# Fills of the splat stage collected at every sixth slot, ternary weights made once, softmax and store of the expert stages moved, score banks 3 + 3 to 4 + 2

### What does this kernel compute?

```python
x = L0_attn_a_query                      # (4, 512, 256), float32
x = x + attention_16_heads_of_128(layernorm(x))
x = x + ternary_ffn(layernorm(x))        # _L0_ffn
x = x + differential_attention(layernorm(x))
x = x + ternary_ffn(layernorm(x))        # the same weights
x = x + splat_attention(layernorm(x))    # 16 heads of 16, two softmaxes a head
x = x + mixture_of_experts(layernorm(x))
x = x + rotary_attention(layernorm(x))   # 16 heads of 16
x = x + mixture_of_experts(layernorm(x)) # the same weights

def ternary_ffn(x):
    w_q = clip(round(w / (mean(abs(w)) + 1e-5)), -1, 1)
    return (normalise(x) * gamma + beta) @ w_q.T + bias

def splat_attention(x):
    scores = q @ k.T / sqrt(16)                       # causal
    std_out = (softmax(scores) @ v) @ Wo.T
    # gauss, dirp: 8 features a head of q and of k, by exp and tanh
    gsa = scores + sensitivity * (amp * qg @ kg.T + strength * (amp * qg * qd) @ (kg * kd).T)
    gsa_out = (softmax(gsa) @ v) @ Wo.T
    return (1 - blend) * std_out + blend * gsa_out

def mixture_of_experts(x):
    flat = top_6_of_64(softmax(x @ gate.T))[:, mapping]
    scalar = flat.sum(-1)
    soft = softmax(where(flat == 0, -1e9, flat), axis=-1)
    return sum(scalar[e] * expert_e(x, soft[e]) for e in range(8)) + shared_expert(x)
```

### Which lines change?

The constant S_BANKS goes from three to four banks and E_BANKS from three to two, in all three strip stages. In the splat stage the slots of the plan are set so that fills fall on every sixth slot, several to a slot, with an order among those of one slot; the values of a unit are one fill. A lane's opening matmuls (mask rows, or the splat stage's maxima) are issued ahead of the slot's scores. In the strip stages the layer norm is spread over slots, one tile each. The ternary weights are made in the big stage and kept. In the expert stages the second softmax is issued earlier on VectorE and ScalarE, and its transposes come one pair and one output later on TensorE. The last expert stage stores each batch by itself.

```diff
+            def ffn_mean():
+
+                pe.wait_ge(abs_done.sem, abs_done.at(0, 1))
+                nc.tensor.matmul(c.bank[:, S0, 0:1], c.all_ones[:, :], ffn_limit[:, 0:1], start=True, stop=True)\
+                  .then_inc(mean_filled.sem, 1)
+
+            def ffn_shift():
+
+                pe.wait_ge(ternary_ready.sem, ternary_ready.at(0, 1))
+                for k in range(KD):
+                    last = nc.tensor.matmul(c.bank[0:1, TB, 0:D], ffn_affine[:, 1, k:k + 1], ffn_w[:, k, :],
+                                            start=(k == 0), stop=(k == KD - 1))
+                last.then_inc(shift_filled.sem, 1)
+
...
             def start():
                 transpose_x(0, (TB, OTB))
+                ffn_mean()
                 pe.wait_ge(norm.xT_ready.sem, norm.xT_ready.at(0, KD))
                 pe.wait_ge(w_loaded[0].sem, w_loaded[0].at(0, 16))
                 project(0, 0)
                 project(0, 1)
                 pe.wait_ge(qk_ready.sem, qk_ready.at(0, 1))
                 project(0, 2)
+                ffn_shift()
...
+            def sum_weights():
+
+                dve.wait_ge(ffn_loaded.sem, ffn_loaded.at(0, 48))
+                nc.vector.tensor_reduce(ffn_limit[:, 0:1], ffn_w[:, :, :], axis=AX.XY, op=ALU.add,
+                                        apply_absolute_value=True).then_inc(abs_done.sem, 1)
+
+            def make_ternary():
+
+                link = lambda ins: ffn_chain.link(dve, ins)
+                low = c.ffn_scaled[:, :, :]
+                dve.wait_ge(mean_filled.sem, mean_filled.at(0, 1))
+                link(nc.vector.tensor_scalar(ffn_limit[:, 1:2], c.bank[:, S0, 0:1], 0.5 / (D * D), 0.5e-5, ALU.mult, ALU.add))
+                link(nc.vector.tensor_scalar_mul(ffn_limit[:, 2:3], ffn_limit[:, 1:2], -1.0))
+                link(nc.vector.tensor_scalar(low, ffn_w[:, :, :], ffn_limit[:, 2:3], None, ALU.is_lt))
+                link(nc.vector.scalar_tensor_tensor(ffn_w[:, :, :], ffn_w[:, :, :], ffn_limit[:, 1:2], low, ALU.is_gt, ALU.subtract))
+                dve.sem_inc(ternary_ready.sem, 1)
+                for k in range(KD):
+                    nc.vector.tensor_scalar(c.ffn_scaled[:, k, :], ffn_w[:, k, :], ffn_affine[:, 0, k:k + 1], None, ALU.mult)
+
+            def shift_bias():
...
             def start():
                 norm.moments(dve, 0)
                 norm.rows(dve, 0)
+                sum_weights()
                 scale_bias(0, 0, 0)
+                make_ternary()
                 copy_v(0, 0)
+                shift_bias()
...
-S_BANKS, E_BANKS, M_BANKS = (0, 1, 2), (3, 4, 5), (6, 7)
+S_BANKS, E_BANKS, M_BANKS = (0, 1, 2, 3), (4, 5), (6, 7)
...
-    V_LAG = LANES + E_LAG + (2 if selected else 1)
-    V_GAP = 1
-    ROWS_LAG = V_LAG + V_GAP + 2
-    OUT_LAG = ROWS_LAG + {"rope": 2, "splat": 3, "differential": 16}[kind]
+    gathered = kind == "splat"
+    V_LAG = LANES + E_LAG + (4 if gathered else 2 if selected else 1)
+    V_GAP = 0 if gathered else 1
+    ROWS_LAG = V_LAG + (LANES if gathered else V_GAP + 2)
+    OUT_LAG = ROWS_LAG + {"rope": 2, "splat": 6, "differential": 16}[kind]
 
     def batch_slot(b):
         return b * per_batch * LANES
 
     fed = kind != "rope"
-    MOMENTS, NORMED, FIRST_T, PROJECT = {"rope": (-44, -42, -38, -34), "differential": (-60, -57, -52, -48),
-                                         "splat": (-90, -87, -82, -78)}[kind]
-    FED_MOMENTS, FED_NORMED, FED_T, FED_Y = (MOMENTS - at for at in ((19, 16, 11, 7) if kind == "splat" else (18, 15, 10, 6)))
+    MOMENTS, FIRST_T = {"rope": (-50, -38), "differential": (-66, -52), "splat": (-73, -62)}[kind]
+    FED_MOMENTS, FED_T, FED_Y = (MOMENTS - at for at in ((19, 7, 1) if gathered else (18, 8, 4)))
+    NORMED, FED_NORMED = MOMENTS + 2 * NT + 2, FED_MOMENTS + 2 * NT + 2
+    made = (("q", QH), ("k", KH), ("v", VH))
+    if kind == "splat":
+        made = (("q", QH), ("k", KH), ("qf", D), ("kf", D), ("v", VH))
+    MADE = {"rope": -34, "differential": -48, "splat": -56}[kind]
     START = FED_MOMENTS if fed else MOMENTS
-    ARGUED, BENT = -62, -40
+    ARGUED, BENT = -36, -24
...
         start = batch_slot(b)
+        step = 0 if gathered else 1
         if fed:
-            plan += [(start + FED_T + k, "fT", b, k) for k in range(KD)]
-            plan += [(start + FED_Y + 2 * half, "fy", b, half) for half in range(2)]
-        plan += [(start + FIRST_T + k, "xT", b, k) for k in range(KD)]
-        at = start + PROJECT
-        made = (("q", QH), ("k", KH), ("v", VH))
-        if kind == "splat":
-            made = (("q", QH), ("k", KH), ("qf", D), ("kf", D), ("v", VH))
+            plan += [(start + FED_T + step * k, "fT", b, k) for k in range(KD)]
+            plan += [(start + FED_Y + 2 * step * half, "fy", b, half) for half in range(2)]
+        plan += [(start + FIRST_T + step * k, "xT", b, k) for k in range(KD)]
+        at = start + MADE
         for what, n in made:
             for part in wide(n):
-                plan.append((at, what, b, part))
-                at += 2
+                plan.append((at + 2 * step * part, what, b, part))
+            at += LANES // 2 if gathered else 2 * len(wide(n))
         for g in range(NG):
             first = start + g * span
-            plan += [(first - 3 - 2 * (len(strips) - i), f"{what} strip", b, g) for i, what in enumerate(strips)]
+            for i, what in enumerate(strips):
+                before = 8 - 6 * i if gathered else 3 + 2 * (len(strips) - i)
+                plan.append((first - before, f"{what} strip", b, g))
             plan.append((first + span + 4, f"{topped} top strip", b, g))
         out = (per_batch * (b + 1) - 1) * LANES + OUT_LAG
         for at in range(per_batch):
             u = b * per_batch + at
             plan += [(u * LANES + V_LAG + V_GAP, "values", b, at), (u * LANES + ROWS_LAG, "rows", b, at)]
-        plan += [(out + k, "oT", b, k) for k in range(KD)]
-        plan += [(out + 2 + half, "y", b, half) for half in range(2)]
-    plan.sort(key=lambda f: f[0])
+        plan += [(out + step * k, "oT", b, k) for k in range(KD)]
+        plan += [(out + (2 + half if not gathered else LANES // 2), "y", b, half) for half in range(2)]
+
+    def rank(what):
+
+        order = ("values", "rows", f"{topped} top strip", "q strip", "k strip", "k2 strip")
+        return order.index(what) if what in order else len(order)
+
+    plan.sort(key=lambda f: (f[0], rank(f[1])))
...
-                if n >= 2 and what != "values":
+                if n >= 2 and (gathered or what != "values"):
...
-                    last = values(bank, b, part, range(1, NT))
+                    last = values(bank, b, part, range(NT) if gathered else range(1, NT))
...
-            def shifted_scores(lane):
+            def open_shifted(lane):
 
                 u, lane_kind, j = unit_of(lane)
                 b, g, m = group_of(u)
@@ -1805,19 +1856,23 @@
                 if lane >= len(E_BANKS):
                     after(pe, exp_done, lane - len(E_BANKS) + 1)
                 rows = slice(STRIP * j, STRIP * (j + 1))
-                s = b * NG + g
                 bank = c.bank[:, E_BANKS[lane % len(E_BANKS)], :]
-                for i, at in () if selected else KEY_LANES[lane_kind]:
-                    for part in range(NT):
+                for i, at in KEY_LANES[lane_kind]:
+                    for part in range(0 if selected else NT):
                         first = at + part * STRIP
                         nc.tensor.matmul(bank[:, first:first + STRIP], future[rows, part, :], eye[rows, :],
                                          start=(at == 0 and part == 0), stop=False, skip_group_check=True)
-                queries = top_strip[:, s % 2, :]
-                if kind == "splat":
-                    for i, at in KEY_LANES[lane_kind]:
-                        nc.tensor.matmul(bank[:, at:at + T - i * P], minus[rows, m, :], queries[rows, i * P:T],
+                    if kind == "splat":
+                        nc.tensor.matmul(bank[:, at:at + T - i * P], minus[rows, m, :], top_strip[rows, (b * NG + g) % 2, i * P:T],
                                          start=(at == 0), stop=False, skip_group_check=True)
-                    queries = queries_of(m, s)
+
+            def shifted_scores(lane):
+                u, lane_kind, j = unit_of(lane)
+                b, g, m = group_of(u)
+                rows = slice(STRIP * j, STRIP * (j + 1))
+                s = b * NG + g
+                bank = c.bank[:, E_BANKS[lane % len(E_BANKS)], :]
+                queries = queries_of(m, s) if kind == "splat" else top_strip[:, s % 2, :]
                 keys = strip["k2" if m and kind == "differential" else "k"][:, s % 3, :]
...
+                if 0 <= slot - E_LAG < lanes:
+                    open_shifted(slot - E_LAG)
                 if 0 <= slot < lanes:
                     scores(slot)
                 if 0 <= slot - E_LAG < lanes:
                     shifted_scores(slot - E_LAG)
```

(152 more changed lines are left out.)

20 lines of the change are left out of this document (3 added, 17 removed).

### What does the profiler show before the change?

How to read it: one execution, slowest core, us unless ns; L and a number is a source line. 1 busy time by engine, 2 the same in 40 slices (tenths; PEclk the granted TensorE clock), 3 DMA queues, 4 the chain that set the end, 5 groups by cost and what they waited for, 6 DMA issues and landing times. The chain is left out here.

```text
span 3636.3 us, 51293 instructions
## 1 busy us (share of the span) xinstructions
PE 3445.1 (95%) x19198; PEld 2023.2 (56%) x19198; DVE 1742.8 (48%) x6264; ACT 1105.8 (30%) x2251; POOL 418.2 (11%) x569
## 2 busy tenths in 40 slices
PE   8999999997999998799999979999989998899998
PEld 5666666664555554555565554444446665444444
DVE  4455554554566563455655453333346554333333
ACT  2333333331355453244545521000004453100000
POOL 0000000001133243022231210000000000000000
PEclk9999999997799998799999989999999998999999
DMA  2111111110000000000000011222100001122111
GB/s 68 51 39 52 46 42 49 46 46 20 1 1 1 1 1 18 7 1 1 2 1 1 1 56 18 46 33 47 18 16 1 1 2 57 13 33 47 32 32 32
DMA packets 32835, 89.13 MB, mean 25 GB/s; under 512 B 6004, under 2 KB 9716, under 8 KB 30328
## 3 DMA queue, kind: packets, MB, share of 16 engines
q1 hardware_dynamic: 29160, 76.38, 9.2%
q0 software_dynamic: 3472, 9.97, 0.9%
HBM read 67.33 MB, written 2.10 MB: 19 GB/s over the span
## 5 line engine op out<-in xcount | busy, mean ns | idle before, releaser
L2149 DVE CUSTOM_DVE_ANT_0 splat_added<-bank,strip_mask 128x384 f32<-128x384 f32 (+3 forms) x512 | 227.4, 488 | 189.2 <-PE bank L1795 188.5
L2149 DVE CUSTOM_DVE_ANT_0 differential_added<-bank,strip_mask 128x384 f32<-128x384 f32 (+3 forms) x512 | 229.6, 488 | 154.2 <-PE bank L1795 150.6
L1795 PE MATMUL bank<-differential_k_strip,differential_q_strip 32*128 32x512 f32 (+3 forms) x1024 | 265.3, 495 | 5.6 <-DVE differential_q_rows L2149 4.6
L592 DVE COPY big_pT<-bank 128x128 f32<-128x128 f32 (+3 forms) x256 | 125.4, 490 | 300.1 <-PE bank L423 300.1
L1823 PE MATMUL bank<-differential_top_strip,differential_k_strip 32*128 32x512 f32 (+3 forms) x1024 | 262.6, 476 | 1.4 <-ACT differential_pT L1907 1.4
L2699 ACT ACTIVATE moe_silu<-bank 128x512 f32<-128x512 f32 x64 | 38.3, 598 | 738.9 <-PE bank L2594 738.9
L529 ACT ACTIVATE big_probs<-big_masked,big_neg_max 128x128 f32<-128x128 f32 (+3 forms) x256 | 142.7, 558 | 355.3 <-DVE big_neg_max L579 355.3
L1907 ACT ACTIVATE splat_pT<-bank 128x512 f32<-128x512 f32 (+1 forms) x384 | 188.3, 525 | 199.7 <-PE bank L1823 198.4
L1907 ACT ACTIVATE differential_pT<-bank 128x512 f32<-128x512 f32 (+1 forms) x384 | 186.7, 525 | 202.3 <-PE bank L1823 201.8
L402 PE MATMUL bank<-x_normed_T,big_w 128*128 128x512 f32 x512 | 244.1, 600 | 0.8 <-ACT x_normed_T L241 0.7
L2587 PE MATMUL bank<-moe_xeT,moe_w 128*128 128x512 f32 x512 | 236.8, 605 | 0.0
(11 more groups left out here) (389 smaller groups left out, 6760.3 us busy)
## 6 DMA issues: line engine op xcount, KB each, us to landing
big_w<-in_big_w SPq DMA_DIRECT2D x64, 449.0 KB, 3.2
moe_w<-in_moe_w SPq DMA_DIRECT2D x16, 1248.0 KB, 5.6
moe_rep<-moe_softT SPq DMA_DIRECT2D x128, 128.0 KB
big_wo<-in_big_wo POOLq DMA_DIRECT2D x64, 128.0 KB, 2.3
moe_sw<-in_moe_shared SPq DMA_DIRECT2D x2, 1088.0 KB, 5.3
out<-x_resid SPq DMA_DIRECT2D x1, 2048.0 KB, 7.5
x_resid<-in_x POOLq DMA_DIRECT2D x1, 1536.0 KB, 7.7
x_resid<-in_x SPq DMA_DIRECT2D x1, 512.0 KB, 3.9
```

Source lines behind the costliest of these rows:

```text
L592: nc.vector.tensor_copy(pT[:, slot, 0:i + 1, i * P:(i + 1) * P], c.bank[:, TB, 0:(i + 1) * P].rearrange("p (j q) -> p j q", q=P))\
L1795: last = nc.tensor.matmul(bank[:, at:at + (i + 1) * P], queries[rows, i * P:(i + 1) * P], keys[rows, 0:(i + 1) * P], start=True, stop=True)
L2149: last = nc.vector.tensor_tensor_reduce(scratch, bank[:, at:at + width], mask[:, T - width:T], 1.0, -3e38, ALU.add, ALU.max, top)
```

### How long did it take before?

| | value |
|---|---|
| median time | 3630.47 us (3626.77 to 3632.28) |
| profiled execution's own time | 3637.93 us |
| its span | 3636.3 us |
| busy, share of the span: PE | 3445.1 us, 95% |
| PEld | 2023.2 us, 56% |
| DVE | 1742.8 us, 48% |
| ACT | 1105.8 us, 30% |
| POOL | 418.2 us, 11% |
| mean granted TensorE clock | 0.955 of full speed |
| DMA out<-x_resid, 2048 KB, issue to landing | 7.5 us |
| DMA x_resid<-in_x, 512 KB, issue to landing | 3.9 us |

### What was predicted before the run?

The prediction took TensorE, busy 605.5 of 640 us in the splat stage's quiet stretch, as the engine that never rests; 3630 - 50 - 12 - 12 + 2 - 5 + 10 = 3563 us, range 3480 to 3640.

### Faster or slower?

Change in run time: +3.2%.

The changed kernel takes 3743.86 us (median of four runs, 3737.48 to 3751.77) against 3628.62 us before: 1.0318 times as long, 95% interval 1.0295 to 1.0342. Its profiled execution has a span of 3750.1 us at a mean granted clock of 0.936, against 3636.3 us at 0.955.

The account below looks back on a forecast made before the run.

Parts of the forecast that it names:

- the pace of the ring: Splat stage: with two banks for transposed scores, lanes were estimated at some 0.75 to 0.85 us each, against 1.67 us.
- Collecting the fills: Splat stage: fills at every sixth slot leave five slots of overlapping lanes, 0.13 us less per lane, -50 us.
- The lost bank in the differential and rotary stages: Differential and rotary stages: nothing is collected, and some slots wait for the exponential, +10 us.
- The ternary weights made once: Two lead-ins: waits for ternary weights, 5.1 + 4.5 + 9.5 us, go away in part, -12 us.
- The cost of making them in the first stage: First stage: making the ternary weights there adds 2 us.
- The softmax moved and the store split by batch in the expert stages: Both expert stages: most of 16.1 us of softmax waits goes, -12 us; storing the last batch alone, -5 us.
- The rival named: All 960 lanes: two-bank ring costs 0.1 us more than fourth score bank saves, splat gains nothing, about 3700 us; slower 0.17.

### Why was the prediction wrong?

The forecast was 3563 us, from a sum of -67 us. The time is 3743.86 us: slower by 115 us where a gain was forecast, and 104 us above the upper end of the range, 3640 us.

The main cause is the bank taken from transposed scores, whose lanes take their banks in turn, as a ring. With three and three banks put back and nothing else, the changed kernel took 3595.69 us, 148 us less and 0.9906 of the time before (0.9886 to 0.9926). The rest of the change gains 33 us. With the bank split alone, the kernel before lost 51 us, so the other two thirds come from how the rest of the change meets the short ring. With the fourth score bank left unused the changed kernel took 3758.39 us, not resolved from 3743.86: the exchange bought nothing that can be measured.

**The step that failed: the pace of the ring.** The prediction put a ring of two banks at 0.75 to 0.85 us a lane, set that against 1.67 us, a lane's mean over 640 us of the splat stage, and so counted on a gain. Both sides were wrong. The trace of the changed kernel shows a turn of 1.93 us for two 512-wide lanes: 1.28 us from a lane's opening matmul to its exponential, 0.60 us of exponential, 0.05 us back, so 0.97 us a lane. And 1.67 us is a lane with its share of fills, and too long at that: the last 92 us of those 640 lie in the expert stage, whose first transpose starts at 2107.5 us, and from the first to the last splat maximum a lane took 533.4/384 = 1.39 us. What the ring must keep up with is the lanes alone. Six lanes between two groups of collected fills took 5.10 us with three banks, 0.85 us a lane, and 5.85 us with two.

**Collecting the fills, counted as -50 us.** Before, a fill in about every second slot gave the exponentials time, so a ring of two was free there: with the bank split alone, the kernel before took 535.6 us from the first to the last splat maximum, against 533.4. Collecting the fills takes that cover away. With collected fills and scores issued first, the same stretch took 590.5 us with two banks and 526.0 with three; spreading the fills again with two banks gave 549.3. Even with three banks the changed kernel took 523.0 us there against 533.4, some 10 us less, at a granted clock of 0.93 against 0.97. A second gain stands ahead of the stage: from the last values matmul of the differential stage to the first splat maximum it is 96.0 us before, 83.4 us after, and 99.9 us with the fills spread again. So the term was right in direction and, at some 23 of 50 us, more than twice too large. With three banks, no run takes collecting apart from the rest of the change.

**The lost bank in the differential and rotary stages, counted as +10 us.** Their stretches grew by 41.8 and 24.6 us. In the differential stage this is mainly the wait at the head of a slot: the wait for a free bank of transposed scores now stands ahead of the slot's scores, so when TensorE waits for an exponential, the scores behind it wait too. With the scores issued first and the two banks kept, first to last maximum went from 527.5 back to 484.5 us, and the whole kernel from 3743.86 to 3693.72. With three banks the same reordering was worth some 15 us, at the edge of what the intervals separate. The prediction gave the new order no term. In the rotary stage it is mainly the ring itself: the stretch was 347.1 us before, 365.2 with the bank split alone, 371.7 with the whole change, 364.9 with the two banks kept and the scores issued first, and 349.9 with three banks put back.

**The ternary weights made once, counted as -12 us.** About nothing. Ahead of the differential stage TensorE waited 7.2 + 5.1 us for the ternary weights and 5.5 us for normalised rows, 17.8 us; after, it waits 16.8 us for normalised rows alone. Two preparations ran side by side, and removing the one that came last uncovered the other. The prediction saw the second wait and still counted 12 of 19 us. Ahead of the splat stage the gain of 12.6 us comes with the plan of the collected fills, not with the weights: with the fills spread again and the weights still made once, it was gone. The cost of making them in the first stage, put at 2 us, doesn't show: its last transposes of probabilities start at 842.7 us before and at 843.0 us after.

**The softmax moved and the store split by batch in the expert stages, counted as -12 and -5 us.** Right in kind, a little too small: the first expert stretch is 12.7 us shorter, the second, with the store, 15.6 us: 28 us against 17. Both waits of 8.1 us for the softmax are gone, 16.2 us. From the start of the last output matmul to the end it is 10.3 us before and 5.4 after, so the store is worth 4.9. No run takes the other 7 us apart.

**The rival named.** The slower outcome that the prediction priced at 3700 us was this ring, at 0.1 us in each of 960 lanes. Measured against three banks it is 148/960 = 0.15 us. It was given little weight, a chance of 0.17 for any slower outcome, because each part was costed against the kernel before, in which fills hide the ring, and not against the order that the same change makes.

### What carries over to other kernels?

Size a ring of buffers by its turn over its depth: read the turn (fill, hand-over, drain, back) from the trace and compare it with the densest stretch that the new order will hold, not with a mean over stretches with other work in it. Where one change removes cover (collected fills) and another shortens a ring, cost them together. Ahead of moving an instruction with a wait to the head of an in-order queue, ask what stands behind it. Before crediting a removed wait, look for what else TensorE would be waiting for in that same gap.

### What did the runs show of the hardware?

The granted clock was lower in the runs with many short waits, though not each time. These are windows of 20 us in the differential stage of the changed kernel (TensorE's busy us and matmuls come first, the clock is third from the end), where all listed waits for exponentials over the stage sum to some 10 us:

```profile
980.00:1000.00 20.00, 19.65 (x140) 11.55 (x143) 11.45 (x51) 10.36 (x21) 7.77 (x10) 0.87 0.01 2
1000.00:1020.00 20.00, 19.66 (x130) 8.85 (x127) 9.66 (x42) 9.21 (x18) 8.18 (x10) 0.78 0.01 2
1020.00:1040.00 20.00, 19.65 (x116) 9.16 (x118) 8.46 (x36) 7.87 (x15) 2.95 (x6) 0.73 0.00 1
```

of the changed kernel with three and three banks:

```profile
980.00:1000.00 20.00, 19.89 (x159) 10.57 (x158) 13.79 (x60) 12.18 (x26) 10.07 (x13) 1.00 0.01 2
1000.00:1020.00 20.00, 19.99 (x180) 10.45 (x172) 11.20 (x49) 10.94 (x22) 8.83 (x11) 1.00 0.01 2
1020.00:1040.00 20.00, 19.89 (x155) 10.90 (x156) 15.51 (x72) 12.13 (x25) 7.31 (x11) 1.00 0.00 1
```

and of the changed kernel with the fourth score bank left unused, which has the same 28 waits, 8.3 us, ahead of the differential scores:

```profile
980.00:1000.00 20.00, 19.40 (x150) 10.76 (x152) 12.44 (x50) 11.15 (x23) 8.85 (x11) 1.00 0.01 1
1000.00:1020.00 20.00, 19.68 (x159) 9.88 (x161) 11.61 (x52) 10.79 (x21) 9.75 (x13) 1.00 0.01 2
1020.00:1040.00 20.00, 19.33 (x155) 10.56 (x148) 12.34 (x50) 10.56 (x21) 5.36 (x9) 1.00 0.00 1
```

In the first, TensorE is busy for 19.65 us of 20 and yet runs at the lower of its two levels (1.2 instead of 2.4 GHz) for part of the time. The three windows hold 140 + 130 + 116 = 386 matmuls, against 494 with three banks and 464 with the same waits at full clock. The busy share doesn't show this, as a slower matmul counts as more busy time: the 386 fill 58.96 us, the 464 fill 58.41. With the same waits the clock was 1.00 in the last run, and in the first one in every window from 1080 to 1320 us. Over the whole stage, from first to last maximum, it was 0.91 and 0.92 in the two runs with these waits and 0.94 to 0.97 in the other six. The Trainium skill, on the page "TensorE: Matmul & The Clock Gate", section "A second HAM failure mode: psum-queue depth-cycling", tells of a kernel whose short idles between matmul groups, as it cycles through PSUM banks, make the clock move between its levels. The means over the stage lean that way; the windows at 1.00 with the same waits show that such idles alone don't settle it here.

How much of the 148 us between two and three banks is clock isn't settled. From the first to the last splat maximum the clock was 0.89 over 600.6 us with two banks and 0.93 over 523.0 us with three, so at most 0.11 x 600.6 - 0.07 x 523.0 = 29.5 of the 78 us between them; in the differential stage, 0.91 over 527.5 and 0.96 over 489.5 us, at most 28 of 38. These are estimates of upper bounds, reached only if TensorE set the pace all along.

The repeated wait is there to be seen in the changed kernel's list of waits: TensorE waited for splat exponentials 94 times, 39.0 us, by far the most frequent. The Trainium skill, on the page "Perfetto Trace Analysis", section "Optimization Strategy", reads one gap that repeats over a stretch as a sign that there may be too few buffers for the next tile; here the trace agrees, since one more bank in the ring took those waits from 39.0 to 1.1 us.
